# Attention loads moved from SyncE's queue to ScalarE's, and each transposing transfer of probabilities cut in two

**Trace summary.** One profiled execution on the slowest core, in us unless ns is written; L12 is line 12 of the kernel. 1 busy time (PEld: TensorE's weight loads), 2 busy tenths in 40 slices (PEclk: granted clock), 3 DMA queues, 4 the chain that ended last, 5 costly groups with the idle time before them and its releaser, 6 DMA issues. The chain is left out here.

```text
span 2776.4 us, 41217 instructions
## 1 busy us (share of the span) xinstructions
PE 2626.6 (95%) x11392; PEld 2098.6 (76%) x11392; DVE 1622.3 (58%) x2785; ACT 1209.9 (44%) x1896; POOL 1520.1 (55%) x1872
## 2 busy tenths in 40 slices
PE   7999999899999978999999999999999999997999
PEld 5888888688888855787777777777777777775777
DVE  6421244542124466777777777776877777773642
ACT  3211122221112255666666666666665666661210
POOL 4110556511055327768668677676786776782511
PEclk9999999999999988999999999999999999998999
DMA  6443556544355589999899999998998999990511
GB/s 218 118 135 94 172 175 186 171 136 129 99 174 178 178 206 196 208 197 211 188 209 192 206 198 199 192 219 183 198 213 187 202 200 200 196 184 13 156 49 39
DMA packets 1084579, 472.41 MB, mean 170 GB/s; under 512 B 817088, under 2 KB 1005504, under 8 KB 1084352
## 3 DMA queue, kind: packets, MB, share of 16 engines
q1 hardware_dynamic: 912800, 382.04, 60.5%
q10 hardware_dynamic: 171552, 88.10, 10.7%
HBM read 180.62 MB, written 88.08 MB: 97 GB/s over the span
## 5 line engine op out<-in xcount | busy, mean ns | idle before, releaser
L1125 DVE TENSOR_REDUCE mx<-ps_s 128x1 f32<-128x512 f32 x768 | 526.8, 688 | 316.8 <-PE ps_s L53 297.8
L962 POOL TENSOR_SCALAR arena_a<-pt 128x512 fp32r<-128x512 f16 x768 | 474.8, 618 | 426.3 <-PE ps_o L53 315.7
L1117 DVE SCALAR_TENSOR_TENSOR rows<-ps_s,ri,rows 128x512 f16<-128x512 f32 (+1 forms) x512 | 519.4, 1014 | 43.5 <-ACT rows L1087 34.0
L1077 ACT ACTIVATE ps_s<-ps_s,nm 128x1536 f32<-128x1536 f32 x256 | 387.9, 1515 | 352.1 <-DVE nm L1154 349.6
L1087 ACT ACTIVATE rows<-ps_s,ri 128x512 f16<-128x512 f32 (+1 forms) x512 | 432.8, 897 | 134.7 <-DVE ri L1135 134.4
L964 POOL TENSOR_SCALAR arena_b<-pt 128x512 fp32r<-128x512 f16 x768 | 474.8, 618 | 0.0
L217 POOL TENSOR_SCALAR w_hi<-stage_a 128x2048 fp32r<-128x2048 f32 x46 | 89.3, 1942 | 565.5 <-PE ps_u L53 529.5
L51 PE MATMUL ps_s<-arena_a,arena_b 128*128 128x512 f32 x768 | 315.2, 410 | 47.6 <-DVE rows L1117 34.8
L51 PE MATMUL ps_o<-arena_a 128*128 128x512 f32 x768 | 309.8, 403 | 42.8 <-POOL arena_b L964 42.4
L51 PE MATMUL ps_u<-w_hi,kvx_hi 128*128 128x512 f32 x768 | 306.6, 399 | 2.8 <-DVE e_lo L513 2.8
L53 PE MATMUL ps_s<-arena_a,arena_b 128*128 128x512 f32 x768 | 306.1, 399 | 0.0
(11 more groups left out here) (146 smaller groups left out, 4499.0 us busy)
## 6 DMA issues: line engine op xcount, KB each, us to landing
stage_a<-in_w_kvq SPq DMA_DIRECT2D x48, 1024.0 KB, 5.7
q_hi_s<-e_hi ACTq DMA_DIRECT2D x64, 256.0 KB, 2.4
q_lo_s<-e_lo ACTq DMA_DIRECT2D x64, 256.0 KB, 2.8
arena_b<-q_hi_s SPq DMA_DIRECT2D x64, 256.0 KB, 3.0
arena_b<-q_lo_s SPq DMA_DIRECT2D x64, 256.0 KB, 3.3
w_raw<-in_wo SPq DMA_DIRECT2D x64, 256.0 KB, 3.7
k_hi_s<-e_hi ACTq DMA_DIRECT2D x48, 256.0 KB, 2.4
k_lo_s<-e_lo ACTq DMA_DIRECT2D x48, 256.0 KB, 2.8
```

The lines of the kernel that those rows point to most:

```text
L962: nc.gpsimd.tensor_scalar(pt_hi[:, y % 2, :], pt16[:, n % 2, j, :], 1.0, 1.0, ALU.mult, ALU.mult).then_inc(s_chi, 1)
L1077: nc.scalar.activation(whole, whole, ACT.Exp, bias=nm[:, t % 2:t % 2 + 1], accum_out=rs[:, t % 2, 0:1]).then_inc(s_exp, 1)
L1117: nc.vector.scalar_tensor_tensor(p16[:, t % 2, 1, part.start * CW:part.stop * CW], ps_s[:, t % 2, part, :].rearrange("p c q -> p (c q)"), ...
L1125: nc.vector.reduce_max(mx[:, t % 2, i:i + 1], ps_s[:, t % 2, chunks(t // QT, t % QT)[i], :], AX.X)\
```

**Old kernel.**

| what | value |
|---|---|
| time, median of 3 runs | 2784.83 us (2784.1 to 2785.31) |
| the profiled execution's own time | 2778.2 us |
| its span | 2776.4 us |
| PE (TensorE) busy, share of the span | 2626.6 us, 95% |
| DVE (VectorE) busy | 1622.3 us, 58% |
| POOL (GpSimd) busy | 1520.1 us, 55% |
| ACT (ScalarE) busy | 1209.9 us, 44% |
| q1, the queue of SyncE | 382.04 MB, 60.5% of 16 DMA engines' span |

**Task.**

```python
def xattn(latents, context, Wq, Wk, Wv, Wo, q_norm_w, k_norm_w):   # latents (2, 512, 1024), context (2, 1024, 1024)
    kv = concatenate([context, latents], axis=1)                    # 1536 keys
    q = rms_norm(heads(latents @ Wq), q_norm_w)                     # 32 heads of 128
    k = rms_norm(heads(kv @ Wk), k_norm_w)                          # 8 heads of 128, each for 4 query heads
    v = heads(kv @ Wv)
    probs = softmax(einsum('bhgqd,bhkd->bhgqk', q, k) / sqrt(128))
    out = einsum('bhgqk,bhkd->bhgqd', probs, v)
    return merge(out) @ Wo                                          # (4096, 1024)

x = x + xattn(layernorm(x), ctx, Wq, Wk, Wv, Wo, q_norm_w, k_norm_w)
x = x + experts(layernorm(x), A, B, Wr)      # router over 64 experts, top 16, rank 16
```

**Modification.** All loads of the attention leave SyncE's program and are issued by ScalarE, after its work of a slot, in slots between its pass of half floats and its next exponentials. Keys of chunks 1 and 2 go together in one slot, and the loads of the output weight are spaced by six slots (before: by five, nine and six). Each plane's transpose is two transfers of six tiles, and each waits only until the tiles of its own half of the place in `pt16` have been read. The counts of the semaphores double.

```diff
         def turned(k, t):
-            return k * (8 * TOPS) + (8 * TOPS + 16 * (t // 2 + 1))
+            return k * (16 * TOPS) + (16 * TOPS + 32 * (t // 2 + 1))
...
-        W_AT = {WO_FROM - 24 + 5 * i: i for i in range(GRP)}
-        W_AT.update({WO_FROM + 6 * i: GRP + i for i in range(GRP)})
+        W_AT = {WO_FROM - 23 + UNIT * i: i for i in range(2 * GRP)}
...
         def _(sp):
...
             def turn(k, t, half, ready, done):
                 n, i = t // QT, t % QT
-                sp.wait_ge((s_chi, s_clo)[half], tiles(k, (n - 2) * KT + KT - 1))
-                sp.sem_inc(s_carry, 1)
-                sp.wait_ge(ready, tops(k, t, 2))
-                sp.sem_inc(s_carry, 1)
-                sp.dma_start(pt16[:, n % 2, half * KT:(half + 1) * KT, i * P:(i + 1) * P],
-                             p16[:, t % 2, half, :], transpose=True).then_inc(done[t % 2], 16)
+                for part in range(2):
+                    tls = slice(part * KT // 2, (part + 1) * KT // 2)
+                    sp.wait_ge((s_chi, s_clo)[half], tiles(k, (n - 2) * KT + tls.stop - 1))
+                    sp.sem_inc(s_carry, 1)
+                    if part == 0:
+                        sp.wait_ge(ready, tops(k, t, 2))
+                        sp.sem_inc(s_carry, 1)
+                    sp.dma_start(pt16[:, n % 2, half * KT + tls.start:half * KT + tls.stop, i * P:(i + 1) * P],
+                                 p16[:, t % 2, half, tls.start * P:tls.stop * P], transpose=True)\
+                        .then_inc(done[t % 2], 16)
...
-                    if exists(k, s):
-                        n = s // KT
-                        if s % KT == 0 and not (first and n < 2):
-                            sp.wait_ge(s_score, tiles(k, (n - 1) * KT - 1))
-                            loads.query(sp, k, n)
...
...
         def _(act):
...
+            def fetch(k, s):
+                first = isinstance(k, int) and k == 0
+                n = s // KT
+                if exists(k, s) and s % KT == 5 and not (first and n < 2):
+                    act.wait_ge(s_score, tiles(k, (n - 1) * KT - 1))
+                    loads.query(act, k, n)
+                for b in range(NB):
+                    start = b * HALF
+                    if not exists(k, start) or first and b == 0:
+                        continue
+                    if s == start + 2:
+                        act.wait_ge(s_score, tiles(k, start - HALF - 1))
+                        loads.key(act, k, b, 0)
+                    if s == start + LAG_S - 1:
+                        for c in range(1, NCH):
+                            act.wait_ge(s_score, tiles(k, start - NCH + c - 1))
+                            loads.key(act, k, b, c)
+                    for m in range(loads.NV):
+                        if s == start + LAG_V - KT + (m + 1) * V_CHUNK + (0, 2, 1)[m]:
+                            act.wait_ge(s_pv, tiles(k, start - KT + (m + 1) * V_CHUNK - 1))
+                            loads.value(act, k, b, m)
+                if w_piece(k, s, W_LEAD):
+                    back, i = w_piece(k, s, W_LEAD)
+                    half, h = divmod(i, GRP)
+                    act.wait_ge(s_wlo, splits(k, i - 1 - back * 2 * GRP))
+                    act.dma_start(w_raw, wo[bass.ds(k * (GRP * DH) + (h * DH - back * GRP * DH), DH),
+                                            half * WHALF:(half + 1) * WHALF]).then_inc(s_wst, 16)
...
             def run(k):
                 for s in slots(k):
...
+                    fetch(k, s)
```

More of the change, by code:

```diff
@@ L881, in _ @@
             for r in range(2):
-                sp.sem_inc(s_thi[r], 8 * TOPS)
-                sp.sem_inc(s_tlo[r], 8 * TOPS)
+                sp.sem_inc(s_thi[r], 16 * TOPS)
+                sp.sem_inc(s_tlo[r], 16 * TOPS)
             def turn(k, t, half, ready, done):
                 n, i = t // QT, t % QT
-                sp.wait_ge((s_chi, s_clo)[half], tiles(k, (n - 2) * KT + KT - 1))
-                sp.sem_inc(s_carry, 1)
-                sp.wait_ge(ready, tops(k, t, 2))
-                sp.sem_inc(s_carry, 1)
-                sp.dma_start(pt16[:, n % 2, half * KT:(half + 1) * KT, i * P:(i + 1) * P],
-                             p16[:, t % 2, half, :], transpose=True).then_inc(done[t % 2], 16)
+                for part in range(2):
[8 more added lines that the diff above has]
+                        .then_inc(done[t % 2], 16)
             def run(k):
                 for s in slots(k):
-                    first = isinstance(k, int) and k == 0
                     t = at(k, s, LAG_THI, NCH)
```

**Predicted.** In the attention, TensorE (239.8 of 250 us busy) and the DMA engines (0.96) were taken as nearly full. About 22 us gained less 6 us charged gives 16 us, so 2769 us, range 2738 to 2810.

**After the run.** Slower: a run takes 2.0% more time than it did.

The kernel got slower: 2838.8 us (2830.0 to 2852.29, 4 runs) against 2785.07 us (2784.1 to 2787.85, 4 runs), a ratio of 1.0195 with a 95% interval of 1.0154 to 1.0237. The profiled execution of it has a span of 2838.0 us.

A forecast was written before the change was run, and what follows sets the result against it.

The forecast's parts named there:

- the split: SyncE's transposes in the attention: a plane's first half starts before the whole place is read; no gain of its own sized.
- the loads' move: Attention: ScalarE's queue frees weight loads from blocked transposes; with the split, about 22 of TensorE's 37.6 us wait goes.
- strongest way to lose: DMA engines: six tiles cost over half of twelve; 0.15 us for each of 512 planes, ending near 2802 us; slower 0.33.
- the bound of 60 us: Attention: no win beyond TensorE's idle time, 10.2 us in 250 or about 60 us in the stage.
- The charge of 6 us: ScalarE: six loads in one slot, 2.2 us, twice per key head, can reach the score banks; 6 us in all.

**Why the prediction was wrong.**

**The main cause.** A transposing transfer of half the size holds SyncE's queue, which issues it, for three quarters of the time (1.50 against 1.98 us). So cutting each plane (the high or the low half floats of 128 queries' probabilities, twelve tiles) in two put half as much again into that queue, and with the loads in flight beside it that is more than TensorE's pace leaves room for. The least issue time was 1.274 us for twelve tiles in the kernel before, 1.209 us for six in the changed kernel, and 1.188 us for four where each plane was cut in three. The mean hold, with what lies between two issues, was 1.98, 1.50 and 1.39 us for twelve, six and four tiles with the loads moved to ScalarE's queue. With the loads moved but the planes whole, the kernel took 2729.5 us; with the planes cut in two as well 2838.8 us; cut in three 3402.8 us. So the split cost 109 us on top of the moved loads, and the loads' move won 53 us against 2782.8 us before. All that follows is per softmax of 128 queries, from 1200 to 2400 us: the queue's hold is 1200 us less its waits, over the number of transposes in the stretch, times those that 128 queries take. In the first two rows SyncE's queue also issues the loads, and the hold includes them.

| kernel | transposes in 1200 us | queue waits, us | queue held, us | 128 queries took, us | time, us |
|---|---|---|---|---|---|
| before: loads on SyncE's queue, whole planes | 405 | 194.9 | 4.96 | 5.93 | 2782.82 |
| loads on SyncE's queue, planes cut in two | 724 | 11.6 | 6.57 | 6.63 | 2968.37 |
| loads moved, whole planes | 417 | 372.8 | 3.97 | 5.76 | 2729.49 |
| loads moved, high plane cut in two | 625 | 183.8 | 4.88 | 5.76 | 2745.83 |
| as changed, but loads of queries, keys and values of an eighth | 830 | 11.9 | 5.73 | 5.78 | 2745.96 |
| as changed | 777 | 35.5 | 5.99 | 6.18 | 2838.8 |
| loads moved, planes cut in three | 865 | 0 | 8.32 | 8.32 | 3402.78 |

With the loads moved, TensorE sets the pace while the hold is under 5.76 us; beyond it the queue does. (Before, 5.93 us were not set by the queue's total; see the loads' move.) From whole planes to the change, 0.42 us per 128 queries times 256 of them is 108 us, which is the split's loss of 109. Of the 0.42 us, 0.24 are hold beyond 5.76 us; 0.18 are waits that the queue still had for the softmax, and VectorE in its turn waited for transposes there (21.9 us in the stretch). That these two waits feed each other is read from the lists and was not tested apart.

**The step that failed: the split, counted as a gain with a risk in the engines.** The prediction let the split help by starting half a plane earlier, and charged nothing for it in its sum. The wait that this was to shorten was not what held the kernel up: with the loads moved and the high plane alone cut, the queue's wait for a free place fell from 89.5 to 0.3 us, and the kernel took 2745.8 us against 2729.5 us, for with whole planes GpSimd waited for no transpose from 1200 to 2400 us. The prediction's strongest way to lose named the right condition, that half a transfer costs more than half of a whole one, but sized it at 0.15 us a plane, without a row to take that from, and laid it on the DMA engines, because back to back a whole plane took 2.2 us against a bare issue of 1.44 us; it was to end at 2802 us. Measured, a plane's hold on the queue went from 1.98 to 3.00 us (half of 3.97 and 5.99): 1.0 us, seven times as much, and in the queue. The engines were not the limit: with whole planes they ran at a share of 0.98 and moved 206 GB/s, in the changed kernel 0.94 and 192 GB/s; cut in three, 0.68, with the longest hold of all. The bare issue of 1.44 us for twelve tiles was among the rows that the prediction read, but its sum in effect let that shrink with the tiles, and nothing in that trace showed a transfer of another size.

**The slack that was not counted.** The prediction did not weigh the transposes against their queue. It could have: in the kernel before the queue waited 194.9 of 1200 us, which is 0.96 us per 128 queries (202.5 of them), and the loads that were to leave are 48 per key head, or 1.5 per 128 queries. At a mean issue of 0.51 us in that trace the loads free 0.8 us, which with the waits makes 1.7 us. Two more issues of over 1.2 us per 128 queries ask for 2.4 us or more; that six tiles take so long was known only afterwards.

**Right, and undersized: the loads' move.** 16 us were predicted for both halves of the change together (22 us gained, 6 us charged to ScalarE); the loads' move alone won 53.3 us, within the bound of 60 us that TensorE's idle time set. From 1000 to 2400 us GpSimd's wait for weight pieces, 32.7 us, disappeared from the list, its wait for transposes fell from 28.8 to 10.0 us (82.4 with one of 72.4 at the stage's start), and TensorE's waits for GpSimd fell from 37.6 to 25.5 us and for VectorE from 30.1 to 18.7 us. The charge of 6 us, for six loads in one of ScalarE's slots, rested on a misreading and was not seen: no slot of the changed kernel has more than four, and TensorE waited less for the score banks, not more. (A key head took about 190 us, 32 times 5.93, where the prediction put 177; no term of its sum hangs on it.) TensorE's idle time in 1200 us went from 51.9 to 26.4 us; per 128 queries that is 0.13 us, or 33 us over the stage. Its busy time per 128 queries fell by 0.04 us (5.67 to 5.63), some 10 us more. The last 10 us were not traced, nor was the new spacing of the weight loads tried apart from the change of queue.

**The bytes of the loads are the last straw.** Beside whole planes the changed kernel loses its 109 us only with both, the cut planes and the whole loads: undoing the cut gives all of it back, small loads give 93 us. With the change whole but the loads of queries, keys and values cut to an eighth of their bytes, the kernel took 2746.0 us. The queue was then still held 5.73 of 5.78 us. Loads in flight on the other queue add 0.26 us per 128 queries (5.99), and that puts the queue over TensorE's pace. They do so by lengthening the issue: over all transposes of the stretch its mean is 1.293 us against 1.227 us with the small loads, and four times the difference is the 0.26 us. The transposes also land later (median 3.3 against 2.8 us after their issue). Why an issue lengthens beside loads is not shown.

**What was not tried.** To spread the transposes over SyncE's and ScalarE's queues might halve the hold on each. The Trainium skill, in "DMA: Bandwidth & Descriptors", section "Silent corruption: two transposing streams in flight at once", says that transposes from two queues in flight together can corrupt each other's output without an error; no run here shows it, and none was made.

**What to carry to other kernels.**

Before a transposing transfer is cut, count the issues: the number per step of the pipeline times 1.4 to 1.5 us for pieces like these (here 1.2 us of issue, what lies between two, and what other loads in flight add) must stay well under the step's time, and the queue's list of waits says how much is free. A wait that the cut removes on a queue is worth nothing if the consumer was not waiting for it, and a change made of two halves is worth running half by half: here one half won 53 us and the other lost 109. Loads that stand between dependent transfers on one in-order queue are worth moving to another engine's queue when that engine has pauses.

**What the runs showed of the hardware.**

- The least issue of a transposing transfer is nearly flat in its size: 1.188, 1.209 and 1.274 us for four, six and twelve tiles of 128x128 half floats in the traces of the planes cut in three, the change and before (1.413 us for twelve with the loads moved). The mean issue is less flat: 1.21, 1.29 and 1.76 us for four, six and twelve, with the loads moved. A plain load of 256 KB took 0.37 us to issue in the same queue. The Trainium skill, in "DMA: Bandwidth & Descriptors", section "Rules for kernel authors", says to gather many small transfers into a large one and puts the mostly-overhead range below 64 KB. The direction agrees, the bound does not carry over to a transpose's issue: six tiles are 192 KB.
- A DMA share near 1 did not mean a limit: the fastest kernel of this study has the highest share, 0.98.
- Where TensorE stalled more, its granted clock was lower and its work took longer. With planes cut in three it was idle 23% of the stretch, the granted clock had a mean of 0.90 (a mix of its two levels), and 128 queries kept it busy 6.44 us; with whole planes 5.63 us at 0.99. In the changed kernel it was 5.74 us at 0.98.
